# Twenty-four places in place of eight for the last image's expert weights, landing counted in fours

## The diff under test

The last image uses 24 places: the 8 of `ring` and 16 more of the same size in `got`. Its first 24 blocks are loaded ahead of the stages, the last 16 of these once all tiles are summed, and block i waits for block i - 24. In all images, a group of four places shares one semaphore, and TensorE waits once per group, for all four blocks, in both stages; before, it waited for each block, in the first stage right ahead of the block's matmul.

```diff
+ALL_SLOTS = 24
...
+def slots_of(n):
+
+    return ALL_SLOTS if n == N - 1 else SLOTS
+
+
+def landed_of(n, i):
+
+    uses = (n * 2 * EXPERTS // SLOTS if i % slots_of(n) < SLOTS else 0) + i // slots_of(n)
+    return i % slots_of(n) // QUADS, 16 * QUADS * (uses + 1)
...
         ring = sb("ring", [P, SLOTS, HID])
+        spare = got[:].rearrange("p s k c -> p (s k c)")
+
+        def slot(n, i):
+            k = i % slots_of(n)
+            return ring[:, k] if k < SLOTS else spare[:, (k - SLOTS) * HID:(k - SLOTS + 1) * HID]
...
-        w_landed = [sem(f"w_landed{s}") for s in range(SLOTS)]
+        w_landed = [sem(f"w_landed{s}") for s in range(ALL_SLOTS // QUADS)]
...
                 def load_weights(n, i):
                     g = n * 2 * EXPERTS + i
-                    if g >= SLOTS:
-                        sp.wait_ge(w_used, g - SLOTS + 1)
+                    if i % slots_of(n) < SLOTS or i >= slots_of(n):
+                        if i >= slots_of(n):
+                            sp.wait_ge(w_used, g - slots_of(n) + 1)
+                        elif g >= SLOTS:
+                            sp.wait_ge(w_used, g - SLOTS + 1)
+                    else:
+                        sp.wait_ge(sampled, TILES)
                     src = io["e_w1"] if i < EXPERTS else io["e_w2"]
                     e = i % QUADS * PERQ + i % EXPERTS // QUADS
-                    sp.dma_start(ring[:, g % SLOTS], src[ds(e * P, P), :]).then_inc(w_landed[g % SLOTS], 16)
+                    sp.dma_start(slot(n, i), src[ds(e * P, P), :]).then_inc(w_landed[landed_of(n, i)[0]], 16)
...
-                        for i in range(SLOTS):
+                        for i in range(slots_of(n)):
                             load_weights(n, i)
-                        for i in range(SLOTS, 2 * EXPERTS):
-                            yield at.weights(i - SLOTS) + 1
+                        for i in range(slots_of(n), 2 * EXPERTS):
+                            yield at.weights(i - slots_of(n)) + 1
                             load_weights(n, i)
...
+                            group, full = landed_of(n, QUADS * i)
+                            pe.wait_ge(w_landed[group], full)
                             for q in range(QUADS):
-                                g = n * 2 * EXPERTS + QUADS * i + q
-                                pe.wait_ge(w_landed[g % SLOTS], 16 * (g // SLOTS + 1))
                                 nc.tensor.matmul(bank[0][32 * q:32 * q + 32, 0:HID],
                                                  diag[:, (q * PERQ + i) * 32:(q * PERQ + i + 1) * 32],
-                                                 ring[:, g % SLOTS, :], start=(i == 0), stop=(i == PERQ - 1),
+                                                 slot(n, QUADS * i + q), start=(i == 0), stop=(i == PERQ - 1),
                                                  skip_group_check=True).then_inc(w_used, 1)
```

More of the change, by code:

```diff
@@ L842, in rest @@
                                 hdiag_ready.wait(pe, n, 4)
-                            for q in range(QUADS):
-                                g = (n * 2 + 1) * EXPERTS + QUADS * i + q
-                                pe.wait_ge(w_landed[g % SLOTS], 16 * (g // SLOTS + 1))
+                            group, full = landed_of(n, EXPERTS + QUADS * i)
+                            pe.wait_ge(w_landed[group], full)
                             for c in range(4):
                                 for q in range(QUADS):
-                                    g = (n * 2 + 1) * EXPERTS + QUADS * i + q
+                                    w = slot(n, EXPERTS + QUADS * i + q)
                                     mm = nc.tensor.matmul(bank[1][32 * q:32 * q + 32, 0:C],
                                                           hdiag[c][:, (q * PERQ + i) * 32:(q * PERQ + i + 1) * 32],
-                                                          ring[:, g % SLOTS, c * C:(c + 1) * C],
+                                                          w[:, c * C:(c + 1) * C],
                                                           start=(i == 0 and c == 0), stop=(i == PERQ - 1 and c == 3),
```

## What the kernel has to compute

```python
probs = jax.nn.softmax(logits, axis=1)              # B, S, E: over the tokens of an image
vals, idx = jax.lax.top_k(probs.transpose(0, 2, 1), K)
...
pooled = jnp.einsum('bked,bke->bed', gathered, topv)          # one vector per expert and image
ones = jnp.ones((E, Bn, 1), dtype=x.dtype)
h = jnp.concatenate([pooled.transpose(1, 0, 2), ones], axis=-1)
h = jax.nn.gelu(jnp.einsum('ebd,edh->ebh', h, weight1), approximate=False)
h = jnp.concatenate([h, ones], axis=-1)
out = jnp.einsum('ebh,eho->ebo', h, weight2)        # E=64, D=128, H=512, O=128
...
outputs = outputs.at[jnp.arange(Bn)[:, None], flat_idx].add(weighted)
```

## Where the time went without the edit

| | |
|---|---|
| median of 3 runs | 9670.56 us (9664.21 to 9680.0) |
| profiled execution, its own time | 9660.4 us |
| its span | 9658.6 us |
| busy: PE, DVE, ACT, POOL | 6121.4, 6237.8, 2677.2, 6677.2 us |
| DMA | 905.72 MB, mean 94 GB/s |
| chain that ended last | POOL 46%, PE 19%, issue 16%, DVE 14%, ACT 4%, DMA 1% |

### Its profile

How to read it: one execution, slowest core, us unless ns; L and a number is a source line. 1 busy time by engine, 2 the same in 40 slices (tenths; PEclk the granted TensorE clock), 3 DMA queues, 4 the chain that set the end, 5 groups by cost and what they waited for, 6 DMA issues and landing times.

```text
span 9658.6 us, 104005 instructions
## 1 busy us (share of the span) xinstructions
PE 6121.4 (63%) x33916; PEld 4229.4 (44%) x33916; DVE 6237.8 (65%) x14589; ACT 2677.2 (28%) x6234; POOL 6677.2 (69%) x7062
## 2 busy tenths in 40 slices
PE   4544355676667765676666765676666765576778
PEld 3333233454345533454345543454335543455356
DVE  6777665567756675667756776666766676566424
ACT  3333222322222222322222222322222222222122
POOL 5777777777777777777777777777777777776000
PEclk7666576887768876787778876788768877788889
DMA  4444325222432225222342225222252224321220
GB/s 151 131 132 137 94 72 192 61 61 74 136 116 60 61 74 189 64 60 75 97 156 59 61 74 176 76 60 58 74 194 60 60 74 145 107 60 55 74 83 7
DMA packets 582855, 905.72 MB, mean 94 GB/s; under 512 B 153489, under 2 KB 306961, under 8 KB 580253
## 3 DMA queue, kind: packets, MB, share of 16 engines
q0 software_dynamic: 225792, 462.87, 17.1%
q1 hardware_dynamic: 356520, 436.19, 13.7%
HBM read 788.36 MB, written 97.26 MB: 92 GB/s over the span
## 4 chain that ended last, share of the span: by engine, by line
POOL 46%; PE 19%; issue 16%; DVE 14%; ACT 4%; DMA 1%; SPq 0%; DVEq 0%; POOLq 0%; ACTq 0%
POOL got L584 46%; PE bank L736 6%; DVE samp L1315 5%; PE bank L725 3%; DVE got L1313 3%; PE bank L926 3%; PE bank L664 2%; DVE xt L1529 1%; PE bank L594 1%; DVE st L1338 1%; PE back_bank L654 1%; ACT wide L1139 1%; ACT L1010 1%; ACT hT L1007 0%; ACT L1003 0%
## 5 line engine op out<-in xcount | busy, mean ns | idle before, releaser
L584 POOL DMA_INDIRECT got<-patch_table,idx x7056 | 6674.8, 946 | 2235.2 <-issue 2144.8
L736 PE MATMUL bank<-rows,wide 128*112 128x129 f32 (+1 forms) x11200 | 1664.1, 296 | 516.6 <-ACT wide L1139 516.6
L736 PEld LDWEIGHTS bank<-rows,wide 128*112 128x112 f32 (+1 forms) x11200 | 1521.9, 194 | 850.5 <-ACT wide L1139 622.9
L1315 DVE TENSOR_REDUCE samp<-got 128x128 f32<-128x4608 f32 x196 | 1552.2, 7919 | 6.7
L1313 DVE TENSOR_TENSOR got<-got,front_bank 128x4608 f32<-128x4608 f32 x196 | 969.6, 4947 | 598.1 <-DMA got<-patch_table,idx 596.5
L725 PE MATMUL bank<-uq,flat 128*128 128x448 f16 (+1 forms) x2800 | 1067.0, 382 | 56.9 <-ACT uq L1027 56.0
L1139 ACT ACTIVATE wide<-bank 128x448 f32<-128x448 f32 (+1 forms) x1400 | 734.8, 540 | 1123.7 <-PE bank L725 1119.7
L1529 DVE SCALAR_TENSOR_TENSOR xt<-bank,share,xt 112x128 f32<-112x128 f32 x1792 | 626.9, 350 | 298.8 <-PE bank L926 246.8
L926 PE MATMUL bank<-c_r_w,u4T 128*112 128x512 f32 x896 | 530.2, 690 | 312.8 <-DVE xt L1529 225.7
L612 PE MATMUL front_bank<-c_w_om,featT 128*128 128x108 f32 x392 | 113.4, 384 | 675.3 <-issue 668.8
L725 PE MATMUL bank<-flat 128*128 128x448 f16 (+1 forms) x1400 | 534.3, 382 | 0.0
(11 more groups left out here) (233 smaller groups left out, 9317.5 us busy)
## 6 DMA issues: line engine op xcount, KB each, us to landing
ring<-in_e_w SPq DMA_DIRECT2D x1024, 256.0 KB
got<-patch_table,idx POOLq DMA_INDIRECT x7056
patch_table<-ring SPq DMA_DIRECT2D x224, 256.0 KB, 2.6
rows<-in_xT SPq DMA_DIRECT2D x8, 1822.0 KB, 9.5
features<-sel SPq DMA_DIRECT2D x8, 1568.0 KB, 5.8
featT<-features SPq DMA_DIRECT2D x196, 64.0 KB
xin<-in_x SPq DMA_DIRECT2D x196, 64.0 KB
x_dram<-x SPq DMA_DIRECT2D x196, 64.0 KB
```

The lines of the kernel that those rows point to most:

```text
L584: pool.indirect_dma_start(got[:, t % 2, k], None, table, bass.IndirectOffsetOnAxis(ap=idx[:, t % 3, k:k + 1], axis=0))\
L736: mm = nc.tensor.matmul(bank[3 + a // 2][0:TT, (a % 2) * V1:(a % 2 + 1) * V1], E[0:k, g % 4, a * TT:(a + 1) * TT], val[0:k, t, :], start=( ...
L1315: V.tensor_reduce(samp[:].rearrange("p (g c) -> p g c", g=GROUPS), got[:, s].rearrange("p (g k) (q c) -> p g c (k q)", g=GROUPS, q=4), AX. ...
```

## A guess before measuring

The last image's expert stages lie whole on the chain, the first bound by transfers, the second by landing after slots came free; removing both saves 29 us: 9670.6 - 29 = 9641 us, range 9629 to 9656.

## Timing with the edit

The kernel needs nearly the same time, 0.36% less.

The kernel after the change takes 9636.09 us, the median of 7 runs (9623.76 to 9639.93), against 9670.56 us before (7 executions, 9664.21 to 9680.0; in 25 more, run beside the experiments, its median was 9668.61): a ratio of 0.9964, with a 95% interval of 0.9954 to 0.9973, that is 34.5 us less, by the interval 26 to 44 us. The profiled execution took 9623.76 us, the shortest of its runs, with a span of 9622.0 us; so its span is not held against the one of before, but its stages are.

What follows compares the result with a forecast made beforehand.

Steps and rivals of the forecast that it cites:

- The first stage is bound by the transfers, at 0.685 us per block.: Last image's first expert stage: DMA engines always busy at 361 GB/s, 0.685 us per expert's 256 KB; the change removes this.
- The second stage is bound by places that come free too late.: Last image's second expert stage: groups of 2.03 us alternate with waits of 4.3 to 4.9 us; the change removes this.
- What stays is 104 loads, with 2 us until the first lands and 2.03 us for the last group: 76.2 us from the first matmul.: Last image's expert stages after the change: 104 loads take 71.2 us, ending at 9213.7 instead of 9243.1 us, 29 us less.
- The 16 earlier loads delay the image's own load by 0 to 3 us.: Ahead of the last image's expert stages: the 16 earlier loads queue behind the image's own load, given 0 to 3 us.
- Counting in fours costs a few us at most in the first stage of images 0 to 6, and none of it reaches the end.: Images 0 to 6, first stage: changes by a few us at most; the chain there is gathers alone, so nothing reaches the end.
- The strongest way to the other side: First seven images: counting in fours delays TensorE, gathers wait for indices; 5 us per image, 35 in all, give about 9677 us.

## Afterwards

### Why the prediction was right

The time (9641 us forecast, 9636.09 measured) and the mechanism held. The main cause of the gain is that in the last image's second expert stage the loads of expert weights, which set its pace, no longer run dry: with 24 of them allowed at once the stage went from 57.8 to 40.6 us. The second cause is that 16 more blocks have landed when the first stage starts, which went from 44.5 to 34.0 us. Both stages with the pause between them went from 105.7 us (107.2 as the mean of three traces) to 77.9 us, 28 to 29 us of the 34.5 us measured, whose interval is 26 to 44 us. What lies between 29 and 34.5 us is not resolved. The median time less the stages of the profiled execution is 9563 us before and 9558 after, and 9554 to 9560 us for the three kernels that keep only parts of the change, so 5 us is within what such differences scatter. The last image's stages start anywhere within 24 us from trace to trace, within 16 us for the kernel before alone, and no part of the program outside the stages was found to be shorter.

- *The first stage is bound by the transfers, at 0.685 us per block.* It held: with 24 places the groups of four come 2.71 us apart, 0.678 us per block, at 356 GB/s over the stage. TensorE needs less than that, 1.94 us per group at the lower clock. The forecast said that the change removes this limit too; it does not, it shortens the stage by the bytes moved ahead.
- *The second stage is bound by places that come free too late.* It held, and is shown: with 24 places, none of the 16 new ones loaded ahead, the second stage took 39.6 us in place of 57.8, with the DMA engines busy for 0.97 of it in place of 0.75. With all 24 loaded ahead but only eight outstanding it took 60.9 us. So the number of loads outstanding took away the pauses. For both stages the sum is: counting in fours with eight places costs 13.9 us (107.2 to 121.1), 24 loads outstanding save 32.8 (to 88.3), and the 16 blocks loaded ahead save 10.4 more (to 77.9; 9.5 by another pair of runs), near the 10.9 us of their bytes: 29.3 us in all. The forecast read the waits of 4.3 to 4.9 us as alternating with the groups; they are loads on the chain, and a second group runs beneath each of them. TensorE itself waited 28.6 us for loads in this stage before, in 14 waits, and 14.2 us in 13 after. The Trainium skill, in "Perfetto Trace Analysis", section Optimization Strategy, says that the same gap repeating on the engine that should be saturated can mean that there is too little room for the next tile, in number or size of buffers; the trace agrees, as the DMA engines, which are the limit here, went from 0.75 to 0.94 busy with three times the places.
- *What stays is 104 loads, with 2 us until the first lands and 2.03 us for the last group: 76.2 us from the first matmul.* It was 77.9 us. The last group took 2.06 us; from the first load's issue at 9130.65 us to the start of the last group it was 74.8 us, where the forecast had 73.2. Most of the difference is the first group: its matmuls started 5.9 us after that issue, where the forecast's 2 us and four blocks make 4.7. The other 25 groups took 68.9 us, where the forecast had 68.5: three came 3.0 to 3.3 us apart, the rest at 2.71 or less.
- *The 16 earlier loads delay the image's own load by 0 to 3 us.* They didn't: it landed after 9.79 us, and 10.04 before. They landed behind it, in a stretch without other large loads.
- *Counting in fours costs a few us at most in the first stage of images 0 to 6, and none of it reaches the end.* The second half held, and the first was undersized. With eight places and counting in fours the last image's first stage took 58.5 us in place of 44.5. TensorE then waits for the last block of four before it uses any, four places come free within 2 us, and the loads, which had moved 361 GB/s, moved 261; how much of this is the lower clock that came with it (a group took 1.94 us, where 1.06 is its time at full clock) is open. In the first seven images, the stage grew by 6 to 8 us in three (image 5, from first to last matmul: 62.6 to 70.0 us) and changed by 3 us or less in the other four. The gathers covered it: the last image's load was issued at 8976.5 us before and at 8974.0 after, and the first gather already had 2.9 us of lead, at 70.3 us against 73.2. The kernel before alone has this load anywhere from 8976.5 to 8996.6 us in three traces. With 24 places next to nothing of the cost is left in the last image (358 and 355 GB/s with none of the new places loaded ahead), as up to 20 other loads can run on while a group waits.
- *The strongest way to the other side* was that this delay reaches the gathers and costs 35 us in all. It didn't: with fours and eight places in every image the kernel took 9681.24 us and lost 0.1% (0.01 to 0.21%), which the 14 to 15 us that the last image's stages grew by account for.

Image 5's first stage, before and after (line, engine, operation, tile; shortest, median and longest duration in ns; first and last start in us; shape):

```profile
L829 PE MATMUL bank<-ring,diag x128: 592/617/1062, 7000.3 to 7062.9; 128*32 128x512 f32 x128
```

```profile
L851 PE MATMUL bank<-ring,diag x128: 592/1061/1063, 6997.4 to 7067.4; 128*32 128x512 f32 x128
```

### What to carry to other kernels

Where loads set the pace and a wait for landing alternates with short bursts of work, look at the bandwidth of that stage against the best stretch of the same transfers (249 against 361 GB/s here): the gap is what more places can win (57.8 us at 249 GB/s would be 39.9 at 361; it became 40.6), and the bytes already landed when the stage starts come on top. Blocks that are waited for, and so given back, in groups need more places than those used one by one: the same eight places carried 361 GB/s when each block was used as it landed and 261 when TensorE waited for four, at a lower clock. Buffers that a finished phase has left are free places for the tail, where nothing else hides a wait.

### What the runs showed of the hardware

Eight loads of 256 KB kept the DMA engines fully busy as long as each was replaced at once (share 1.00, first stage before); 24 moved the data no faster to speak of, 0.678 us per block against 0.685. This is the rate in GB/s over 40 equal slices, first of the stages before (9137 to 9244 us), where it is steady in the first stage, falls to 27 in the pause and then swings, and then of the stages after (9128 to 9210 us):

```profile
GB/s 5 273 362 398 386 385 384 388 387 387 386 387 388 385 390 382 353 247 27 327 365 139 373 315 172 295 350 266 286 240 247 311 251 336 246 248 296 272 155 6
```

```profile
GB/s 0 27 359 274 369 400 402 388 387 387 388 387 388 383 387 387 388 387 387 387 388 387 385 386 387 388 388 388 383 385 389 387 385 383 387 388 268 42 0 0
```

After the change it holds a plateau of 383 to 389 GB/s, on a single core. The Trainium skill, in "DMA: Bandwidth & Descriptors", section Specifications, puts the limit of HBM per core at about 358 GB/s, as a stack's 716 divided by two cores. The measurement, of a program on one core, is above that share and decides here.

TensorE's granted clock was 1.00, the full 2.4 GHz, in the first stage before, where single blocks came 0.68 us apart, and 0.50 to 0.67, so most of the time 1.2 GHz, where groups of four came with pauses between; a group then took 1.94 us in place of 1.06. With 24 places this cost little beyond the last group's share, by this reckoning about 1 us, as the loads took 2.71 us per group. Over the whole program the mean granted clock was 0.764 to 0.769 in the 25 executions of before and 0.750 to 0.757 in all executions of the kernels that count in fours. In the stretch ahead of the stages, from the issue of the last image's load to the first expert matmul, the same instructions took 161.0 us at a mean granted clock of 0.84, and 155.2 to 157.4 us at 0.86 to 0.88 in the other six traces.
